# Inputs and weights stored in DRAM in the order of the chip's memory, in a fused three-block kernel on eight cores

**Profiler page.** One profiled execution on the slowest core, in us unless ns is written; L12 is line 12 of the kernel. 1 busy time (PEld: TensorE's weight loads), 2 busy tenths in 40 slices (PEclk: granted clock), 3 DMA queues, 4 the chain that ended last, 5 costly groups with the idle time before them and its releaser, 6 DMA issues.

```text
span 216.6 us, 4686 instructions; the slowest of 8 cores (214.6 to 216.6 us)
## 1 busy us (share of the span) xinstructions
PE 204.3 (94%) x1731; PEld 177.0 (82%) x1731; DVE 150.5 (69%) x397; ACT 128.8 (59%) x242; POOL 95.5 (44%) x151
## 2 busy tenths in 40 slices
PE   6899999888999999999999998999999999999894
PEld 6689988687888988889786687898798986898893
DVE  2575312896578365667779988998898999856453
ACT  2436765636434332326367589899799997734651
POOL 3347299653020000720365759889788872000000
DMA  4898975599000000000000009999999999900001
GB/s 122 250 260 225 169 181 120 148 264 345 29 0 0 0 3 0 0 0 5 0 0 0 3 0 219 122 260 158 235 194 243 186 175 267 98 3 2 0 3 48
DMA packets 69144, 23.47 MB, mean 108 GB/s; under 512 B 58752, under 2 KB 69120, under 8 KB 69120
## 3 DMA queue, kind: packets, MB, share of 16 engines
q1 hardware_dynamic: 69120, 23.16, 51.8%
HBM read 11.36 MB, written 0.26 MB: 54 GB/s over the span
## 4 chain that ended last, share of the span: by engine, by line
PE 72%; DVE 11%; DMA 8%; ACT 3%; issue 2%; SPq 1%; POOL 0%; DVEq 0%; ACTq 0%
PE pair L1041 14%; PE pair L1752 9%; PE pair L621 8%; PE one L1056 6%; PE one L1788 6%; DMA b_p_lo<-wide 5%; PE pair L1177 4%; DMA w_raw<-in_wu_t 3%; PE pair L1737 3%; PE pair L590 3%; PE pair L1703 2%; DVE wide L1473 2%; PE one L1186 2%; PE pair L1855 2%; PE one L630 2%
## 5 line engine op out<-in xcount | busy, mean ns | idle before, releaser
L1752 PE MATMUL pair<-b_kq 128*128 128x512 f32 x120 | 32.5, 406 | 1.6 <-DVE wide L1473 1.3
L1752 PEld LDWEIGHTS pair<-b_kq 128*128 128x128 f32 x120 | 21.1, 189 | 6.1 <-issue 1.8
L201 POOL TENSOR_TENSOR ln_var_eps<-ln_mv,eps 128x2 f32<-128x2 f32 (+3 forms) x11 | 2.2, 201 | 43.6 <-DVE ln_mv L194 43.4
L1382 POOL TENSOR_TENSOR wide<-wide 128x512 f16<-128x512 f32 x14 | 16.2, 1160 | 7.3 <-ACT wide L1632 5.8
L1473 DVE TENSOR_TENSOR wide<-pair,wide 128x1024 f16<-128x1024 f32 x15 | 18.3, 1221 | 0.8 <-DMA b_p_lo<-wide 0.7
L995 ACT ACTIVATE f_gate<-pair,gate_s 128x512 f32<-128x512 f32 (+1 forms) x12 | 8.3, 689 | 16.8 <-PE pair L1041 16.8
L1041 PE MATMUL pair<-f_xt_hi,gu_hi 128*128 128x512 f32 x44 | 17.6, 400 | 0.6 <-ACT f_xt_hi L988 0.6
L1614 ACT ACTIVATE pair<-pair,b_neg_max 128x1024 f32<-128x1024 f32 x15 | 16.3, 1086 | 2.8 <-DVE b_neg_max L1455 2.8
L1041 PE MATMUL pair<-f_xt_hi,gu_lo 128*128 128x512 f32 x44 | 17.4, 396 | 0.0
L1788 PE MATMUL one<-b_v,b_p_hi 128*128 128x65 f16 (+1 forms) x288 | 14.8, 193 | 1.4 <-DMA b_p_lo<-wide 1.4
L1632 ACT ACTIVATE wide<-pair 128x1024 f16<-128x1024 f32 x15 | 15.4, 1025 | 0.8 <-DMA b_p_hi<-wide 0.7
(11 more groups left out here) (237 smaller groups left out, 615.7 us busy)
## 6 DMA issues: line engine op xcount, KB each, us to landing
wide<-in_w_proj SPq DMA_DIRECT2D x1, 2048.0 KB, 10.6
wide<-in_w_dq_nope_t SPq DMA_DIRECT2D x1, 1152.0 KB, 6.0
x_res<-in_x SPq DMA_DIRECT2D x3, 256.0 KB, 7.5
wide<-in_w_dq_nope_t SPq DMA_DIRECT2D x2, 384.0 KB, 7.5
wide<-in_gate_t SPq DMA_DIRECT2D x2, 320.0 KB, 5.8
wide<-in_up_t SPq DMA_DIRECT2D x2, 320.0 KB, 3.9
wide<-in_down_t SPq DMA_DIRECT2D x1, 640.0 KB, 4.9
w_dk<-in_w_dk_nope_t SPq DMA_DIRECT2D x1, 512.0 KB, 7.0
```

The lines of the kernel that those rows point to most:

```text
L1382: nc.gpsimd.tensor_tensor(rows_lo[:, h % 2, columns(0)], probs[:, h % 2, columns(0)], rows_hi[:, h % 2, columns(0)], ALU.subtract).then_in ...
L1752: mm = nc.tensor.matmul(s_b[i][h % 2][:, a, :], q[:, h % 2, own], keys[:, a * CH:(a + 1) * CH], start=(n == 0), stop=(n == len(terms) - 1))
```

**Timings so far.**

- median of 3 runs: 218.22 us (217.82 to 232.92)
- the profiled execution: 218.32 us, span of its slowest core 216.6 us
- busy in that span: TensorE matmuls: 204.3 us (94%)
- VectorE, ScalarE, GpSimd: 150.5, 128.8, 95.5 us
- packets of the transfer queue of the loads and transposes: 69120, 23.16 MB
- chain that ended last, by engine: PE 72%, DVE 11%, DMA 8%, ACT 3%

**Computes.**

```python
x = L0_attn_a_x                                   # (2, 1024, 256) float32
x = x + linear_attention(layernorm(x), wq, wk, wv, wu, wo)   # five 256x256 weights, 16 heads
x = x + ffn(layernorm(x), gate_w, up_w, down_w)   # gate, up 704x256, down 256x704, with scales
x = x + latent_attention(layernorm(x), ...)       # causal, 16 heads
x = x + ffn(layernorm(x), gate_w, up_w, down_w)   # the same weights again
# linear attention: Q = relu(x wq')/4, K = relu(x wk')/4, V = x wv', U = silu(x wu')
#   KV = sum over tokens of K V' per head; O = srms_norm(Q KV) * U; out = O wo'
# ffn: (silu(x gate' * gate_s) * (x up' * up_s)) down' * down_s
# latent attention: w_cq 256x192, w_ckv 256x64, w_k_rope 256x64, w_dq_nope 192x2048,
#   w_dq_rope 192x1024, w_dk_nope 64x2048, w_dv 64x2048, w_proj 2048x256
```

**Change tried.** The host stores each input as 128 rows, one for each partition of the chip's memory, with everything that the partition gets side by side. The five weights of the linear attention become one array, and so do gate and up, and the three early projections of the latent attention; down and w_dq get their repeated rows and columns on the host. Each of the first five weights and the three pairs of x tiles then go as rows of 2 KB (two rows of 1 KB before; w_q and w_o go together, as rows of 4 KB), gate and up as rows of 5.6 KB, down as rows of 6 KB, w_dq and w_proj as rows of 16 KB. Tiles 0 and 1 of x keep rows of 1 KB. There are seventeen loads fewer. `w_raw` in the chip's memory is now ordered by weight, so that one weight is contiguous in a partition. The arithmetic is the same, and the waits count fewer transfers. The unshown hunks only read `raw(part)` in place of `w_raw[:, :, part]`, or count the transfers.

```diff
@@ -233,7 +233,8 @@
         sb = lambda name, shape, dt=F32: L.sb(name, shape, dt, ctx)
         sem = lambda name: L.sem("a_" + name, ctx)
         N_KU, N_V, N_Q, N_O = 2 * D, D, D, D
-        w_raw = sb("w_raw", [P, KD, N_KU + N_V + N_Q + N_O])
+        w_raw = sb("w_raw", [P, 5, KD, D])
+        raw = lambda part: w_raw[:, part.start // D, :, :]
         w_hi = sb("w_hi", [P, KD, N_KU + N_V + N_Q + N_O], F32R)
         w_lo = sb("w_lo", [P, KD, N_KU + N_V + N_Q + N_O], F32R)
         K, U = slice(0, D), slice(D, 2 * D)
@@ -297,36 +298,24 @@
         of_half = lambda f: slice(f * HALF * HA, (f + 1) * HALF * HA)
 
         def sync(sp):
-            x_rows = ins["x"].rearrange("(t p) d -> p t d", p=P)
-            x_res = L.x[:, :].rearrange("p (t d) -> p t d", d=D)
-            kd = lambda name: ins[name].rearrange("(k p) n -> p k n", p=P)
+            weights = ins["w_linear"].rearrange("p (n k d) -> p n k d", k=KD, d=D)
 
             def load_x(i):
-                tiles = slice(groups[i][0], groups[i][-1] + 1)
-                sp.dma_start(x_res[:, tiles, :], x_rows[:, tiles, :]).then_inc(x_loaded[i], 16)
+                columns = slice(groups[i][0] * D, (groups[i][-1] + 1) * D)
+                sp.dma_start(L.x[:, columns], ins["x"][:, columns]).then_inc(x_loaded[i], 16)
 
             load_x(0)
             load_x(1)
-            for part, name, loaded in zip((K, U, V), ("wk_t", "wu_t", "wv_t"), kuv_loaded):
-                sp.dma_start(w_raw[:, :, part], kd(name)).then_inc(loaded, 16)
+            for part, loaded in zip((K, U, V), kuv_loaded):
+                sp.dma_start(raw(part), weights[:, part.start // D, :, :]).then_inc(loaded, 16)
             for i in range(2, len(groups)):
                 load_x(i)
-            sp.dma_start(w_raw[:, :, Q], kd("wq_t")).then_inc(qo_loaded, 16)
-            sp.dma_start(w_raw[:, :, O], kd("wo_t")).then_inc(qo_loaded, 16)
-
-            pairs = gu[:, :, 0:2 * FT * P].rearrange("p k (t g n) -> p k t g n", g=2, n=P)
-            for g, name in enumerate(("gate_t", "up_t")):
-                for kk in range(KD):
-                    rows = ins[name][kk * P:(kk + 1) * P, :]
-                    sp.dma_start(pairs[:, kk, :, g, :], rows[:, 0:FT * P].rearrange("p (t n) -> p t n", n=P)
-                                 ).then_inc(raw_loaded, 16)
-                    sp.dma_start(gu[:, kk, 2 * FT * P + g * FR:2 * FT * P + (g + 1) * FR], rows[:, FT * P:FF]
-                                 ).then_inc(raw_loaded, 16)
-            sp.dma_start(dn[:, 0:FT, :], ins["down_t"][0:FT * P, :].rearrange("(t p) n -> p t n", p=P)
-                         ).then_inc(dn_loaded, 16)
-            for half_rows in range(2):
-                sp.dma_start(dn[half_rows * FR:(half_rows + 1) * FR, FT, :], ins["down_t"][FT * P:FF, :]
-                             ).then_inc(dn_loaded, 16)
+            last = slice(Q.start // D, Q.start // D + 2)
+            sp.dma_start(w_raw[:, last, :, :], weights[:, last, :, :]).then_inc(qo_loaded, 16)
+
+            for kk in range(KD):
+                sp.dma_start(gu[:, kk, :], ins["gate_up"][:, kk * GU * P:(kk + 1) * GU * P]).then_inc(raw_loaded, 16)
+            sp.dma_start(dn[:, :, :], ins["down"].rearrange("p (t n) -> p t n", n=D)).then_inc(dn_loaded, 16)
             sp.dma_start(dn_s[:, :], ins["down_s"].to_broadcast([P, D])).then_inc(dn_loaded, 16)
             for s, name in ((L.gate_s, "gate_s"), (L.up_s, "up_s")):
                 sp.dma_start(s[:, :], ins[name]).then_inc(L.w_ffn_loaded, 16)
...
@@ -375,7 +364,7 @@
                     scale = r_len[:, t * HA:(t + 1) * HA].unsqueeze(2).to_broadcast([P, HA, HDA])
                     nc.gpsimd.tensor_tensor(heads, heads, scale, ALU.mult).then_inc(on_done, 1)
 
-            pool.wait_ge(dn_loaded, 16 * 4)
+            pool.wait_ge(dn_loaded, 16 * 2)
             nc.gpsimd.tensor_tensor(dn_scaled[:, :, :], dn[:, :, :],
                                     dn_s[:, :].unsqueeze(1).to_broadcast([P, FT + 1, D]), ALU.mult).then_inc(dn_done, 1)
             for kk in range(KD):
...
@@ -503,7 +492,7 @@
             def weights_hi(part, loaded):
 
                 act.wait_ge(loaded, 16)
-                nc.scalar.activation(w_hi[:, :, part], w_raw[:, :, part], ACT.Copy).then_inc(w_hi_done, 1)
+                nc.scalar.activation(w_hi[:, :, part], raw(part), ACT.Copy).then_inc(w_hi_done, 1)
 
             def turned_hi(t):
                 act.wait_ge(xt_done, t + 1)
@@ -531,11 +520,11 @@
                 nc.scalar.activation(u[:, t, :], ku_b[t % 2][:, D:2 * D], ACT.Silu).then_inc(u_copied, 1)
 
                 if t == 2:
-                    act.wait_ge(qo_loaded, 16 * 2)
+                    act.wait_ge(qo_loaded, 16)
                     for part in (Q, O):
-                        nc.scalar.activation(w_hi[:, :, part], w_raw[:, :, part], ACT.Copy).then_inc(w_hi_done, 1)
+                        nc.scalar.activation(w_hi[:, :, part], raw(part), ACT.Copy).then_inc(w_hi_done, 1)
                 if t in (3, 4):
-                    act.wait_ge(raw_loaded, 16 * 4 * KD)
+                    act.wait_ge(raw_loaded, 16 * KD)
                     kk = t - 3
                     nc.scalar.activation(L.gu_hi[:, kk, :], gu[:, kk, :], ACT.Copy).then_inc(gu_hi_done, 1)
                 if t == 6:
@@ -721,17 +710,15 @@
 
 
 
-LATENT_LOADS = 17
+LATENT_LOADS = 12
 
 
 def load_early_latent_weights(L, sp):
     ins, lat = L.ins, L.w_lat_loaded
-    kd = lambda name: ins[name].rearrange("(k p) n -> p k n", p=P)
-    sp.dma_start(L.w_cqkr[:, :, 0:RQ], kd("w_cq")).then_inc(lat, 16)
-    sp.dma_start(L.w_cqkr[:, :, RQ:RQ + RKV], kd("w_ckv")).then_inc(lat, 16)
-    sp.dma_start(L.w_cqkr[:, :, RQ + RKV:PROJ], kd("w_k_rope")).then_inc(lat, 16)
-    sp.dma_start(L.w_dk[:, :, :], ins["w_dk_nope_t"].rearrange("(h p) r -> p h r", p=P)).then_inc(lat, 16)
-    sp.dma_start(L.w_dv[:, :, :], ins["w_dv_t"].rearrange("(h p) r -> p h r", p=P)).then_inc(lat, 16)
+    by_head = lambda name: ins[name].rearrange("p (h r) -> p h r", h=H)
+    sp.dma_start(L.w_cqkr[:, :, :], ins["w_cqkr"].rearrange("p (k n) -> p k n", k=KD)).then_inc(lat, 16)
+    sp.dma_start(L.w_dk[:, :, :], by_head("w_dk")).then_inc(lat, 16)
+    sp.dma_start(L.w_dv[:, :, :], by_head("w_dv")).then_inc(lat, 16)
     m4 = L.m[:, :].rearrange("p (h k n) -> p h k n", k=2, n=DK)
     rope = ins["w_dq_rope"].rearrange("r (h n) -> r h n", n=ROPE)
     sp.dma_start(m4[:, :, 0, RKV:DK], rope[0:P]).then_inc(lat, 16)
@@ -747,13 +734,8 @@
 def load_late_latent_weights(L, sp):
 
     ins, lat = L.ins, L.w_lat_loaded
-    dq = ins["w_dq_nope_t"].rearrange("(h p) r -> p h r", p=P)
-    late = H - Absorption.PREP
-    for heads in (slice(0, late), slice(late, H)):
-        to = L.w_dq[:, Absorption.place(heads.start):Absorption.place(heads.stop - 1) + 1, :]
-        sp.dma_start(to[:, :, 0:RQ], dq[:, heads, :]).then_inc(lat, 16)
-        sp.dma_start(to[:, :, RQ:2 * P], dq[:, heads, P:RQ]).then_inc(lat, 16)
-    sp.dma_start(L.w_proj[:, :, :], ins["w_proj"].rearrange("(h p) n -> p h n", p=P)).then_inc(lat, 16)
+    sp.dma_start(L.o[:, 0:H * 2 * P], ins["w_dq"]).then_inc(lat, 16)
+    sp.dma_start(L.o[:, H * 2 * P:H * (2 * P + D)], ins["w_proj"]).then_inc(lat, 16)
 
 
 def causal_mask(L):
@@ -1914,26 +1896,35 @@
     w = lambda n: np.asarray(a[n])
 
     columns = lambda v: np.concatenate([v, v[len(v) // P * P:]]).reshape(-1, P).T
-    turned = lambda n: np.ascontiguousarray(w(n).T)
+    turned = lambda n: w(n).T
+    by_rows = lambda v, parts: v.reshape(parts, P, -1).transpose(1, 0, 2)
+    flat = lambda v: v.reshape(P, -1)
     each_twice = lambda n: np.ascontiguousarray(np.repeat(w(n).T, 2, axis=0))
     x = w("L0_attn_a_x")
+
+    gate_up = np.stack([by_rows(turned(f"L0_ffn_{n}_w"), KD) for n in ("gate", "up")], axis=2)
+    whole = gate_up[..., 0:FT * P].reshape(P, KD, 2, FT, P).transpose(0, 1, 3, 2, 4).reshape(P, KD, 2 * FT * P)
+    down = turned("L0_ffn_down_w")
+    rest = np.concatenate([down[FT * P:FF]] * 2)
+    dq = by_rows(turned("L0_attn_b_w_dq_nope"), H)
+    dq = np.roll(np.concatenate([dq, dq[:, :, P:RQ]], axis=2), Absorption.PREP, axis=1)
     arrays = {
-        "wq_t": turned("L0_attn_a_wq"), "wk_t": turned("L0_attn_a_wk"), "wv_t": turned("L0_attn_a_wv"),
-        "wu_t": turned("L0_attn_a_wu"), "wo_t": turned("L0_attn_a_wo"),
-        "gate_t": turned("L0_ffn_gate_w"), "up_t": turned("L0_ffn_up_w"), "down_t": turned("L0_ffn_down_w"),
+        "w_linear": flat(np.stack([by_rows(turned(f"L0_attn_a_w{n}"), KD) for n in "kuvqo"], axis=1)),
+        "gate_up": flat(np.concatenate([whole, gate_up[..., FT * P:FF].reshape(P, KD, 2 * FR)], axis=2)),
+        "down": flat(by_rows(np.concatenate([down[0:FT * P], rest]), FT + 1)),
         "gate_s": columns(w("L0_ffn_gate_s")), "up_s": columns(w("L0_ffn_up_s")),
         "down_s": w("L0_ffn_down_s").reshape(1, D),
-        "w_cq": w("L0_attn_b_w_cq"), "w_ckv": w("L0_attn_b_w_ckv"), "w_k_rope": w("L0_attn_b_w_k_rope"),
```

(13 more changed lines are left out.)

**Forecast.** TensorE, busy for 204 of 216.6 us, was taken to bound the kernel nearly everywhere. At most 0.93 us at the start plus up to 0.45 us were entered as 1.0: 218.2 - 1.0 = 217.2 us, range 216.0 to 218.4.

**Effect.** Run time went up by 1.3%.

The kernel after takes 220.78 us in the median, 1.0127 times the time of the kernel before, with a 95% interval of 1.0101 to 1.0153. The profiled execution took 221.74 us. Where a ratio is given, executions in which some cores ran at a lower clock, and those over 1.5% above the fastest of the same kernel, are left out of it. The change has fourteen loads fewer, not seventeen: the traces list 44 plain transfers on a core before and 30 after, two of them stores in both.

The account below looks back on a forecast made before the run.

Parts of the forecast that it names:

- whose two first transfers stay as they are: At the start, x's first two loads were taken as unchanged, so tile 1's turning still ends at 7.50 us.
- the wait for w_u at the start: The one load wait on the chain that ended last, 6.20 us; after it the chain is matmuls.
- more bytes in the first 8.4 us, and w_u at 7.1 us: At 282 GB/s instead of 148, the first 1,243 KB would be through at 7.1 us instead of 8.4.
- 0.93 us: Most that the eight filler transposes could start earlier: from 8.43 us to tile 1's turning end at 7.50.
- up to 0.45 more: Wait for the low part of w_v at 11.56 us, up to 0.45 us saved if that load comes earlier.
- The way to the other side: Denser later transfers crowd x and w_u, tiles 2 and 3 come a microsecond later: 219.3 us; no separate chance given.

**Why the prediction was wrong.**

The forecast was 217.2 us, a little faster; measured were 220.78 us against 218.22 before, 2.6 us or 1.3% slower.

**The main cause.** The new array for x puts the 1 KB rows of a tile 8 KB apart, where they lay side by side, 128 KB in one piece. Beside the new 2 KB rows of the weights, the loads of the first microseconds then move about half as much: 99 GB/s per core in the mean from 2 to 5 us, 189 before. On five of the eight cores the second tile of x comes after 5 us, on the slowest at 8.02 instead of 4.59, and TensorE starts its products at 12.56 instead of 9.36 us. That is 3.2 of the 3.4 us by which the span of the slowest core grew in the profiled executions. With 1 KB of padding behind each row of x, so that the rows are 9 KB apart, and nothing else changed, the kernel took 217.99 us beside 220.21 on the same chip, and 167 GB/s moved from 2 to 5 us. With x alone put back it took 0.9938 (0.9903 to 0.9972) times the time of the kernel before, against 1.0127 (1.0101 to 1.0153) for the whole change.

**The step that failed: "whose two first transfers stay as they are".** The prediction worked out how early TensorE could go on from the load of tile 1 of x, whose turning ended at 7.50 us, and that load was taken as unchanged since its rows are 1 KB in both kernels. The size of a row in a transfer is one thing and its place in DRAM another; the first had stayed, and the second had gone from adjacent to 8 KB apart. The diff says so, in the load of columns from rows of 8 KB. In place of an unchanged load the slowest core got tile 1 3.43 us later.

**What bounds the change: right before, not after.** The forecast saw that only the wait for w_u at the start lay on the chain, 6.20 us long. That was so. But a chain moves. Once tile 1 comes at 8.02 us, it stands ahead of w_u: the load of x takes 6.73 us of the chain on the slowest core, and behind it the two turns and the thirteen filler transposes take 3.90 us together (0.69 + 1.07 + 0.43 + 1.71), where before only the eight last fillers stood on the chain, with 1.09 us. VectorE takes the statistics of tile 1 before it normalises tile 0, so even the turn of tile 0, which had landed by 3.13 us, began only at 9.02. Tile 1 was not the only late load: ScalarE got w_k at 8.78 us there, where it got it at 6.08 on the slowest core before.

**A second step that no run bears out: more bytes in the first 8.4 us, and w_u at 7.1 us.** The forecast took 1 us out of the start (its terms were 0.93 us, and up to 0.45 more, and it did not say how they make 1.0). It needed wider rows to lift the rate up to 8.4 us from 148 GB/s toward 282. But 148 was the lowest of the eight cores, whose mean was 171, and in the two fast kernels with the new sizes of rows the mean was 167 (x and the five weights in contiguous blocks) and 162 (x rows 9 KB apart). In the kernel with contiguous blocks w_u was there at 8.37 us on the core with the latest first product, against 8.41 before. The first product of the latest core came at 9.32 and 9.01 us in the two, against 9.36, so 0.04 and 0.35 us earlier and not 0.93; in the mean of the cores it came 0.30 and 0.22 us earlier. Their times, 0.9957 (0.9918 to 0.9997) and 0.9923 (0.9893 to 0.9953) of the kernel before, are near the forecast 217.2 / 218.2 = 0.995 or better. That is luck as far as the runs show: where most of that gain comes from they leave open, as the kernel before was not profiled on those chips.

**The way to the other side: right in direction, under half in size, wrong in cause.** The prediction named one way to be slower: later transfers dense enough to crowd x and w_u, at 219.3 us. It stood outside the range of 216.0 to 218.4 us. The rows of 5.6 KB and more are issued from 6.41 us on, on the slowest core, while 4 to 5 us is when little moves. And the kernel with x and the five weights in contiguous blocks, with rows as dense, was fast. One part of it has something to it: with the 2 KB rows of the five weights fewer bytes move from 3 to 4 us, 68 to 109 GB/s against 138 to 149 with their 1 KB rows, whether the kernel is fast or slow. Later on the wide rows do what they were meant to do, with 356 GB/s from 8.4 to 16 us on the slowest core against 282 before, but nothing on the chain waits for those.

**Eight cores, one metric.** The forecast was made from one core. After the change core 1 spans 215.0 us, below the 216.6 of the slowest core before, and core 3 spans 220.0. Four cores had their first product by 8.86 us and four from 9.99 to 12.56. The metric takes the last.

**TensorE is slower after the wait.** TensorE of core 2 had nothing to do for 3.48 us, until 8.88 us, when the late tile 0 was normalised. Its windows, with the granted clock third from the end:

```profile
9.00:10.00 1.00, 1.00 (x5) 1.00 (x6) 0.72 (x2) 0.87 (x4) 0.24 (x1) 0.50 1.08 340
10.00:11.00 1.00, 1.00 (x6) 1.00 (x6) 1.00 (x3) 0.60 (x2) 0.32 (x1) 0.50 1.03 354
11.00:12.00 1.00, 1.00 (x7) 1.00 (x6) 0.70 (x3) 0.38 (x1) 1.00 (x1) 0.57 1.05 387
12.00:13.00 1.00, 1.00 (x9) 0.92 (x8) 0.84 (x5) 0.00 (x0) 0.39 (x2) 1.00 1.03 360
```

The granted clock is at 0.50, the 1.2 GHz level, from 9 to 11 us, and back at 1.00 from 12 us on. On core 3 the eight fillers took 1.91 us where they took 1.09 before, though its records show a granted clock of 1.00, so that there the cause isn't shown. At 1.09 us they would have ended 0.8 us sooner. The eight fillers took 1.53 to 1.91 us on the four cores with a late first product, and 1.08 to 1.10 us on the other four, so the late tile costs more than its own lateness.

**Distances elsewhere.** The Trainium skill, "DMA: Bandwidth & Descriptors", section "Latency and other measured facts", says that rows in HBM whose pitch is a large power of two are copied more slowly, and that a pad of a few KB restores the rate; it lists pitches from 512 KB up and calls the cause, rows that fall on the same channels, an inference. The runs here agree in kind, at a much smaller pitch: 8 KB was slow in the first microseconds, and a pad of 1 KB took the loss away.

**What stays open.** Which part of the memory the rows at 8 KB share no run shows; 9 KB was the only other distance tried. That 8 KB is slow for being a power of two is therefore a guess. The five weights as rows of 2 KB, 10 KB apart, do not make the kernel slower with x put back (0.9938), but with x at 8 KB they make things worse: x alone changed cost 0.4% (1.0003 to 1.0074), with 160 GB/s from 2 to 5 us instead of 99. The two show in different microseconds. From 2 to 3 us the kernels with x at 8 KB move 166 to 182 GB/s, the others 242 to 250. From 4 to 5 us only the kernel with both falls to 38 and, run again, 18 GB/s; all others move 132 to 187. Why isn't known, nor whether the size of the weights' rows or their distance does it. With the five weights put back and the rest as after, four executions ran from 219.04 to 223.11 us, too few and too far apart to size their part. Chips differ: the same kernel after was 1.0127 times the kernel before on one and 1.0024 (0.9988 to 1.0060) on another, where the kernel before took 219.55 instead of 218.22 us. So the late start is there on both, with the first product of the latest core at 12.56 and 12.77 us, and the loss against the kernel before is clear on one only.

**What to carry to other kernels.**

When a layout in DRAM is changed for the sake of wider rows, look at each transfer's distance between rows as well as at their size, and first at those that the kernel starts with. One array with a row for each partition makes every partial load of it scattered; store what is loaded together as one contiguous block (218.95 us here, 0.9957 of the kernel before), or try a pad behind each row (1 KB behind 8 KB here took 217.99 us instead of 220.21). On several cores, read the time of the first product on all of them, for the slowest decides.

**What the hardware showed that was not expected.**

- 128 rows of 1 KB at a distance of 8 KB came as late as 8.02 us on a core, where the same bytes in one piece came at 4.34 to 5.03 at the latest in three kernels, and at 9 KB at 4.82 at the latest.
- It is not every load and not every core: tile 0, of the same form and issued first, was there at 3.13 us on the core that got tile 1 at 8.02, though on core 2 tile 0 itself came only at 6.81:

```profile
6.81 0.43 DVE L187 BATCH_NORM_STATS2 ln_stats<-x_res 128x6 f32<-128x256 f32 x1 [6.81 <-DMA x_res<-in_x]
```

- The loss lies in engines that stand idle as much as in slow packets: on core 7 the transfer engines were busy for 0.08 of the microsecond from 4 to 5 us with four loads under way, and then for 0.95 and 1.00 of the next two. The slow packets of the microsecond before it (79 GB/s at 1.28 busy) are also in the fast kernel with 9 KB (88 at 1.25).
